# Weight pieces later in a dynamic programme, step sizes ahead of a convolution, two waits apart

**Profiler page.** The page is one execution under the profiler, slowest core; times in us unless marked ns, Lnnn a source line. Parts: engine busy times, 40 slices in busy tenths (PEclk is TensorE's granted clock), DMA queues, the critical chain, the costliest instruction groups (busy, mean ns, idle before and its releaser), DMA issues.

```text
span 827.0 us, 16161 instructions
## 1 busy us (share of the span) xinstructions
PE 740.6 (90%) x5740; PEld 581.7 (70%) x5740; DVE 642.0 (78%) x1346; ACT 440.3 (53%) x881; POOL 443.4 (54%) x379
## 2 busy tenths in 40 slices
PE   6965698869699989999989999898899999999997
PEld 4753354346468766788777888686678878888987
DVE  6857499788778899987999897989989795543342
ACT  4964487745544533564545556634447344554442
POOL 6000000000567666798678977766878786543343
PEclk9997799989899999999999999999999999999999
DMA  8859354846132111110111111110212211000000
GB/s 266 219 149 340 85 173 121 265 129 225 31 105 71 36 31 52 50 43 26 40 39 40 39 40 39 35 32 27 85 39 97 77 26 53 1 26 1 27 27 26
DMA packets 65722, 66.79 MB, mean 81 GB/s; under 512 B 13078, under 2 KB 54363, under 8 KB 65388
## 3 DMA queue, kind: packets, MB, share of 16 engines
q1 hardware_dynamic: 64972, 60.37, 24.7%
q10 hardware_dynamic: 672, 5.41, 1.8%
HBM read 51.41 MB, written 13.11 MB: 78 GB/s over the span
## 4 chain that ended last, share of the span: by engine, by line
PE 46%; DVE 17%; issue 10%; POOL 3%; ACT 1%; DVEq 0%; POOLq 0%; ACTq 0%
PE bank L1335 9%; PE bank L1128 7%; PE bank L1129 6%; PE bank L1130 6%; PE bank L1323 4%; DVE d_acc L1944 3%; PE bank L1269 3%; PE bank L1281 3%; DVE d_xc L1961 2%; DVE d_y L1981 2%; PE bank L1396 2%; DVE d_zs L1954 1%; PE bank L1397 1%; PE bank L1398 1%; POOL d_steps L1757 1%
## 5 line engine op out<-in xcount | busy, mean ns | idle before, releaser
L1944 DVE SCALAR_TENSOR_TENSOR d_acc<-bank,cw,d_acc 128x504 f32<-128x504 f32 (+2 forms) x192 | 140.8, 733 | 37.3 <-ACT d_acc L1546 32.2
L1716 POOL TENSOR_TENSOR d_steps<-d_da_s,tri 128x1024 fp32r<-128x1024 f32 x64 | 125.1, 1955 | 28.2 <-DVE d_da_s L1906 28.2
L1737 POOL TENSOR_TENSOR d_yg<-d_y,d_zs 128x512 f32<-128x512 f32 x64 | 84.2, 1316 | 83.7 <-DVE d_y L1981 83.6
L1335 PE MATMUL bank<-w_out,d_yg 128*128 128x256 f32 x512 | 128.1, 393 | 0.0
L1335 PEld LDWEIGHTS bank<-w_out,d_yg 128*128 128x128 f32 x512 | 92.4, 190 | 14.4
L1728 POOL TENSOR_TENSOR d_M<-d_decay,d_G 128x512 f32<-128x512 f32 x64 | 88.4, 1381 | 24.7 <-PE bank L1323 12.3
L1757 POOL TENSOR_TENSOR d_steps<-d_th,d_steps 128x256 fp32r<-128x256 f32 x72 | 53.0, 759 | 72.2 <-ACT d_steps L1641 70.2
L1546 ACT ACTIVATE d_acc<-bank,cb,cw 128x512 f32<-128x512 f32 x64 | 49.7, 777 | 77.4 <-PE bank L1130 77.4
L1703 POOL MEMSET d_gate<- 128x4 f32 x1 | 0.1, 111 | 166.3 <-POOLq L341 166.3
L1128 PE MATMUL bank<-XA,w_in 128*128 128x512 f32 x164 | 70.0, 427 | 11.0 <-DVE d_acc L1944 10.1
L1747 POOL TENSOR_TENSOR d_accq<-d_accq,d_ysq 128x512 f32<-128x512 f32 x60 | 79.2, 1321 | 0.1
(11 more groups left out here) (316 smaller groups left out, 1849.1 us busy)
## 6 DMA issues: line engine op xcount, KB each, us to landing
cr<-in_ctx_dram SPq DMA_DIRECT2D x32, 512.0 KB, 5.1
d_w_tile<-w_low SPq DMA_DIRECT2D x64, 256.0 KB, 2.6
w_raw<-in_L_attn_W_in_dram ACTq DMA_DIRECT2D x2, 2128.0 KB, 16.2
w_low<-a_ct SPq DMA_DIRECT2D x16, 256.0 KB, 4.4
w_in<-e_pair SPq DMA_DIRECT2D x16, 256.0 KB, 3.9
e_pair<-a_ct SPq DMA_DIRECT2D x9, 256.0 KB, 2.8
X<-in_x_dram SPq DMA_DIRECT2D x4, 512.0 KB, 7.8
distances<-a_ds SPq DMA_DIRECT2D x16, 128.0 KB, 3.4
```

The costliest lines, as they stand in the source:

```text
L1335: mm = pe.matmul((p_o0, p_o1)[t // 2][:, half(t)], lhsT=yg[:, i % 2, P * t:P * t + P], rhs=w_out[:, c, :], start=(c == 0 and t % 2 == 0), ...
L1716: pool.tensor_tensor(steps[:, i % 2], da_s[:, g % 2, :, 2 * c:2 * c + 2].rearrange("p q (h o) -> p q h o", o=1).broadcast_to([P, 2 * GT, 2 ...
L1737: pool.tensor_tensor(yg[:, i % 2], y1[:, i % 2], zs[:, i % RING], ALU.mult).then_inc(sm["yg_done"], 1)
L1944: ins = v.scalar_tensor_tensor(a, p_x[:, :].rearrange(AL, t=T)[:, :, 0:T - back], cw[:, i % CT, k:k + 1], a, ALU.mult, ALU.add)
```

**Old kernel.**

| what | value |
|---|---|
| median of 3 runs (lowest, highest) | 828.93 us (827.65, 830.71) |
| the profiled execution, its time | 828.83 us |
| its span | 827.0 us |
| PE busy | 740.6 us (90%) |
| DVE busy | 642.0 us (78%) |
| ACT busy | 440.3 us (53%) |
| POOL busy | 443.4 us (54%) |
| granted TensorE clock, mean | 0.965 |

**Task.**

```python
def _align_one(small, large):                 # 256 context rows, 64 tokens
    D = _pairwise_euclidean(small, large)
    R = _dtw_cost(D)                          # r = d + min(up, left, diag)
    i_idx, j_idx, valid = _backtrack(R, T_small, T_large)
    return zeros.at[j_idx].add(small[i_idx] * valid[:, None])

x = x + _L0_xattn_ref(ctx_1024, _layernorm(x))
x = x + _L0_attn_ref(_layernorm(x), W_in, conv_w, conv_b, A_log, D_param, dt_bias, norm_w, W_out)
x = x + _L0_ffn_ref(_layernorm(x), ...)

# in _L0_attn_ref
z, xBC, dt_proj = split(x @ W_in)
x_conv, B_ssm, C_ssm = split(silu(causal_conv(xBC, conv_w) + conv_b))   # 4 taps
dt = softplus(dt_proj + dt_bias);  A = -exp(A_log)
h = exp(A * dt_t) * h + dt_t * x_t * B_t;  y_t = C_t . h + D_param * x_t
y = norm_w * rms_normalised(y * silu(z));  return y @ W_out
```

**Change tried.** The first weight piece enters the programme in chunk 8 (counted from zero) instead of chunk 4, so five pieces run inside it and 21 behind it. The roundings of `later` and `sel` move from ScalarE, behind the last piece, to VectorE, ahead of the look-up; the warming products then wait for the last lower half by themselves. The exponential of `a_exp` moves into the second block. In the first step of the layer the step sizes (`dt_logarithm`, `dt_finish`) come ahead of the first convolution on ScalarE and VectorE. In `project` the wait for `zs_done` moves from before the x products to before the z products.

```diff
-            FIRST, AHEAD = 2, CHUNKS // 2 - 2
+            FIRST, AHEAD = 4, CHUNKS // 2 - 4
...
                     record(last)
+                    v.tensor_copy(later[:, :], later_f[:, :]).then_inc(w_ready, 1)
+                    v.tensor_copy(sel[:, :, :], sel_f[:, :, :])
                     v.wait_ge(s_w, 16 * N_W)
...
                         lower_half(i)
-                    act.activation(later[:, :], later_f[:, :], ACT.Copy).then_inc(w_ready, 1)
-                    act.activation(sel[:, :, :], sel_f[:, :, :], ACT.Copy)
                     act.wait_ge(s_w, 16 * N_W)
...
-                    act.activation(a_exp[:, :], a_exp[:, :], ACT.Exp)
...
                     pe.wait_ge(dve_done, path_near)
+                    pe.wait_ge(w_lower, PIECES)
                     pe.wait_ge(w_ready, 1)
                     keep_warm(pe, 24)
...
                     if i:
                         pe.wait_ge(sm["conv_done"], i)
-                        pe.wait_ge(sm["zs_done"], i)
...
                     mm.then_inc(sm["x_proj"], 1)
+                    if i:
+                        pe.wait_ge(sm["zs_done"], i)
                     mm = split_products(p_z[:, :], ...)
...
-                act.activation(spare[:, :], eps1[:, :], ACT.Sqrt)
+                act.activation(a_exp[:, :], a_exp[:, :], ACT.Exp)
                 for c in range(CT):
                     act.activation(w_out[:, c, :], w_out[:, c, :], ACT.Copy, scale=nw[:, c:c + 1])
+                act.activation(spare[:, :], eps1[:, :], ACT.Sqrt)
...
                 dt_power(0)
+                dt_logarithm(0)
                 take_x(0)
                 tanh_z(0)
-                dt_logarithm(0)
                 tanh_x(0)
...
                 bc_make(0)
+                for _ in dt_finish(0):
+                    pass
                 conv(0)
                 make_g(0, p_s)
                 silu_z(0)
-                for _ in dt_finish(0):
-                    pass
                 silu_x(0)
```

**Outcome.** Change in run time: -1.3%.

The changed kernel takes 818.95 us (median of 4 runs, 818.45 to 820.05) against 829.76 us for the kernel before in the same session (4 runs, 827.65 to 830.71): ratio 0.9874, 95% interval 0.9859 to 0.9889; 10.8 us less by the medians. The profiled execution took 819.29 us, with a span of 817.6 us (before: 828.83 and 827.0) and a mean granted TensorE clock of 0.972 (before: 0.965).

What follows compares the result with a forecast made beforehand. The prediction took the dynamic programme to be bound by VectorE's chain of minima and scans, interrupted by one stall, and TensorE or VectorE to be full elsewhere in the layer. Sum: 828.9 - 9 - 1 - 2 = 817 us, range 812.5 to 821.

Steps and rivals of the forecast that it cites:

- The stall in the dynamic programme, 9 us: In the dynamic programme: with the first weight piece four chunks later, nearly all of VectorE's 8.9 us wait goes, about 9 us.
- The price of two more pieces, none on the path: Behind the programme: two more pieces at 1.5 us each; all end near 166.5 us, just before the warming products can start.
- The step sizes ahead of the first convolution, 1 us: Layer's first step: GpSimd starts some 3 us earlier, but the second projection waits for the later convolution; 1 us gained.
- The split wait, 2 us: Layer's projections: x products run while z's bank is read; eight waits, under a microsecond off each, 2 us gained.
- The main term: The forecast's 9 us from removing VectorE's stall in the dynamic programme.
- the two small ones: The forecast's 1 us for the step sizes ahead of the first convolution and 2 us for the split wait.

**Why the prediction was right, and where it was not.**

The forecast was 817 us, within 812.5 to 821; measured were 818.95 us. It was a sum of four statements.

**The stall in the dynamic programme, 9 us: right, and the whole of the outcome.** The first weight piece stood in TensorE's queue ahead of the product that ScalarE codes from, and it waited for the last of the expert weights to land; ScalarE, and through it VectorE, waited along, 8.88 us in one go. With the first piece four chunks later the weights were there, and the wait is gone from the trace. Doing only this, from chunk 4 to chunk 8, gave 820.55 us; undoing only this in the changed kernel gave 828.60 us, against 828.99 us for the kernel before in that session. That it is the landing, and not the work of the pieces in early chunks, showed when the pieces were left in place and the first three were made to wait for their own transfers alone: VectorE's wait fell to 2.46 us, equal to TensorE's for the first expert's weights, and the kernel took 821.43 us.

The term was a little small. The stalled chunk was 9.25 us over the usual 3.42 us, and the next was 0.9 us over, 10.1 us in all: TensorE came out of 7.7 us of idleness with a granted clock of 0.50, the lower of its levels, and the products for the next step codes took 3.6 us instead of 2.0 us. The forecast had no term for this; no run has the wait without the fall of the clock. The Trainium skill, page "TensorE: Matmul & The Clock Gate", section "What's actually happening", says that an idle TensorE falls to half its clock; the trace agrees, with 0.50 from 89 to 92 us, behind that wait.

**The price of two more pieces, none on the path: right.** 21 pieces behind the programme took 1.50 us each (134.56 to 166.04 us), as the 19 before, and ended 1.2 us before the warming products, which wait for the path that VectorE looks up. The second block began 9.42 us earlier in the profiled execution, as much as the programme ended earlier. By that rate, as an estimate, one more piece behind the programme would have used up the slack.

**The step sizes ahead of the first convolution, 1 us: wrong in sign.** The step was that GpSimd's earlier start on the decay steps outweighs the later second projection. It did start 3.2 us earlier relative to the block, but the second projection waited 4.85 us for the convolution, in which time TensorE's clock fell to 0.50, and then took 5.0 us instead of the 3.1 us that it takes with the step sizes behind. In TensorE's fixed queue the product that uses the steps comes behind that projection. From the block's start to the first gated output took 46.56 us instead of 45.98 us; putting only this part back gave 46.09 us. It costs 0.5 us, too little to be told in the kernel's time (818.76 us with it put back).

**The split wait, 2 us: wrong, about 0.4 us seen.** The forecast took up to a microsecond off each of TensorE's eight recorded waits for VectorE ahead of a projection, 14.2 us in all, as time on the path. All that the split can take off one is z's gate (`d_zs`, 0.68 us), which VectorE computes behind the convolution; for the convolution (`d_acc`) the x products still wait. One step each, first of the kernel before, then of the changed kernel (timeline, 583 to 591 us):

```profile
583.89 0.68 DVE L1954 SCALAR_TENSOR_TENSOR d_zs<-d_zth,bank 128x512 f32<-128x512 f32 x1
...
584.67 0.47 PE L1128 MATMUL bank<-XA,w_in 128*128 128x512 f32 x1 [1.83 <-DVE d_acc L1944]
```

```profile
590.76 0.68 DVE L1956 SCALAR_TENSOR_TENSOR d_zs<-d_zth,bank 128x512 f32<-128x512 f32 x1
590.90 0.80 PE L1128 MATMUL bank<-XA,w_in 128*128 128x512 f32 x1 [2.90 <-DVE d_acc L1946]
```

Before, the x products start 0.1 us after z's gate has ended (584.57 us), now 0.1 us after it has begun. (Both rows name the convolution as what ended the wait, but the start before follows the gate.) So the waits ahead of the x products shrank, from 14.2 us to 12.5 us in the stretch from 205 to 700 us, which leaves out the 4.85 us above; but the time turned up one product later, in front of the decay sums (the product on `d_steps`, L1270), which wait for VectorE all the same. From the waits of PE in the changed kernel in that stretch:

```profile
PE bank L1128 <- DVE d_acc L1946: 12.5, 10, 2.9
PE bank L1270 <- DVE d_bc_acc L1917: 3.5, 3, 1.7
PE bank L1270 <- DVE d_G L1936: 3.1, 2, 1.6
```

The last two had been 2.2 us and 1.9 us (longest 1.0 us each). Where TensorE waited longest there, VectorE was full (29.4 of 30 us busy from 500 to 530 us), and starting TensorE earlier only moved the wait. The 64 steps kept their distance to the kernel before to about 0.1 us, but for some that came 1 us earlier and gave it back, and for the last three. No run undid this part alone. But in all three kernels with the split wait the last three steps gain 0.41 or 0.42 us on the kernel before, and in the two kernels with the joint wait 0.00 and 0.03 us.

So 9 + 1 + 2 = 12 us were forecast; in the traces it was 10.1 us from the programme, -0.6 us from the step sizes and about 0.5 us in the layer, less a start 0.7 us later in the profiled execution: 9.3 us at the last step, where the medians differ by 10.8 us. The main term and its mechanism were right. That the forecast came within 2 us is in part luck: the main term was 1 us too small, and the two small ones together 3 us too large.

**What to carry to other kernels.**

- Work that is slipped into another chain's gaps brings its waits along. On an engine with one fixed queue, place it where its inputs have surely landed, or let it wait for its own transfer and not for the last of a batch; look for one long wait in the middle of an otherwise regular chain.
- Before an operation is moved ahead of another, follow what the other releases: here the earlier result had to wait behind the very projection that the move delayed, and that one ran at half clock besides.
- A recorded wait is worth only the part of it that the change removes, and that only if the engine waited for is not itself full. Here it was full, and the wait moved to the next product.

**What the runs showed of the hardware that was not expected.**

Two loads of 128 KB, issued within the first 1.1 us of their batch, were waited for until 20 us after their issue, while the transfers together moved 393 GB/s and single issues on SyncE's queue held it for 5 to 6 us. The Trainium skill, page "DMA: Bandwidth & Descriptors", section "Issuing engines are not separate DMA queues", states that transfers issued from different engines run on the same 16 DMA engines and interleave. The trace agrees so far as it shows a DMA share of 0.96 to 1.01 with both queues' loads in flight (75 to 82 us); that the large loads delayed the small ones was not tried.

Equal work in the first chunks ran at a granted clock of 0.50 in one kernel's profiled execution and at 1.00 in another's (72 to 76 us), which cost 1.4 us over two chunks: a single trace can miss a gain by more than some parts of this change are worth. Distances within one trace, such as the one from a block's start to its first output, agreed to 0.13 us between kernels that do the same there (45.96 to 46.09 us and 46.50 to 46.56 us).
